# Axial attention block: 192 channels as 128 and side-by-side tails of 64, one softmax for both time tiles, time weights set apart by DMA, MLP output a step later

**Profiler page.** One profiled execution on the slowest core, in us unless ns is written; L12 is line 12 of the kernel. 1 busy time (PEld: TensorE's weight loads), 2 busy tenths in 40 slices (PEclk: granted clock), 3 DMA queues, 4 the chain that ended last, 5 costly groups with the idle time before them and its releaser, 6 DMA issues.

```text
span 2146.9 us, 53727 instructions
## 1 busy us (share of the span) xinstructions
PE 1995.1 (93%) x19008; PEld 1629.1 (76%) x19008; DVE 1466.0 (68%) x3240; ACT 1258.9 (59%) x2758; POOL 593.6 (28%) x929
## 2 busy tenths in 40 slices
PE   6798999999999899999989889999999987999997
PEld 3566788888776688888876668888877666788876
DVE  4799866565579966666468986656558984656562
ACT  2555566667555466666655556666655544565653
POOL 4434222222233322222123422222223431222220
PEclk8899999999999999999999999999999989899998
DMA  2110000000020000000002000000002002000100
GB/s 67 37 46 26 16 17 11 7 11 4 9 56 25 23 21 11 8 7 11 5 15 58 25 20 17 11 7 11 4 9 57 22 24 71 8 7 11 40 12 12
DMA packets 54192, 46.28 MB, mean 22 GB/s; under 512 B 6684, under 2 KB 53284, under 8 KB 54056
## 3 DMA queue, kind: packets, MB, share of 16 engines
q1 hardware_dynamic: 53864, 44.47, 7.5%
q0 software_dynamic: 192, 0.02, 0.0%
HBM read 16.16 MB, written 3.15 MB: 9 GB/s over the span
## 4 chain that ended last, share of the span: by engine, by line
PE 63%; issue 16%; DVE 9%; POOL 7%; ACT 4%; DMA 1%; POOLq 0%; DVEq 0%; ACTq 0%; SPq 0%
PE ps L589 14%; PE ps L598 11%; PE ps L575 7%; PE ps L471 6%; PE ps L518 6%; PE ps L450 4%; POOL kbd L1120 4%; PE ps L495 4%; PE ps L528 3%; PE ps L557 3%; PE ps L481 3%; POOL p L1127 2%; DVE ptt L812 2%; DVE mx L773 1%; ACT kbd L941 1%
## 5 line engine op out<-in xcount | busy, mean ns | idle before, releaser
L786 DVE TENSOR_REDUCE sm<-p 128x12 f32<-128x384 f32 (+1 forms) x256 | 192.4, 751 | 398.3 <-ACT p L967 394.4
L589 PE MATMUL ps<-x,w 97*128 97x256 f32 (+1 forms) x1536 | 351.4, 383 | 7.7 <-ACT gt L999 6.0
L589 PEld LDWEIGHTS ps<-x,w 97*128 97x128 f32 (+1 forms) x1536 | 288.7, 191 | 60.1 <-ACT gt L999 9.6
L967 ACT ACTIVATE p<-p 128x384 f32<-128x384 f32 (+1 forms) x256 | 175.2, 684 | 221.8 <-DVE p L778 220.3
L812 DVE STREAM_TRANSPOSE ptt<-p 32x384 f32<-32x384 f32 x512 | 290.8, 568 | 7.0 <-POOL p L1127 1.6
L598 PE MATMUL ps<-w,gt 128*128 128x192 f32 x1536 | 264.5, 329 | 1.3 <-ACT gt L999 0.7
L598 PEld LDWEIGHTS ps<-w,gt 128*128 128x128 f32 x1536 | 248.1, 190 | 6.0 <-ACT gt L999 3.0
L518 PE MATMUL ps<-kbd,q 64*32 64x128 f32 (+1 forms) x4608 | 229.4, 321 | 23.2 <-DVE p L778 18.3
L1120 POOL TENSOR_SCALAR kbd<-k,mask 128x256 f32<-128x256 f32 x512 | 237.8, 483 | 15.0 <-PE ps L518 10.6
L773 DVE TENSOR_REDUCE mx<-ps 128x12 f32<-128x384 f32 (+1 forms) x256 | 191.6, 748 | 45.5 <-PE ps L518 38.3
L778 DVE TENSOR_TENSOR p<-ps,mx 128x384 f32<-128x384 f32 (+1 forms) x256 | 194.0, 758 | 20.3 <-DVE mx L773 0.2
(11 more groups left out here) (90 smaller groups left out, 3318.7 us busy)
## 6 DMA issues: line engine op xcount, KB each, us to landing
stage<-xt_all SPq DMA_DIRECT2D x64, 192.0 KB, 2.6
stage<-ot_all SPq DMA_DIRECT2D x64, 192.0 KB, 2.6
w<-in_L_conv_W SPq DMA_DIRECT2D x8, 576.0 KB
h<-in_x SPq DMA_DIRECT2D x8, 384.0 KB, 6.5
xt_all<-in_x SPq DMA_DIRECT2D x1, 3072.0 KB, 13.4
out<-h SPq DMA_DIRECT2D x16, 192.0 KB, 2.0
wv_t<-in_L_conv_Wv_t SPq DMA_DIRECT2D x4, 144.0 KB, 2.3
wv_s<-in_L_conv_Wv_s SPq DMA_DIRECT2D x4, 144.0 KB
```

What stands on the lines that cost most here:

```text
L589: mm = pe.matmul(bank((Y0, Y1)[j % 2], m * GTOK, (m + 1) * GTOK), w1[0:rows, c, (2 * j + m) * P:(2 * j + m + 1) * P], x3[0:rows, c, :], st ...
L786: dve.tensor_reduce(sm[:, :], pr[g.u][t][:, 0:HEADS * seq].rearrange("p (h k) -> p h k", h=HEADS), AX.X, ALU.add).then_inc(sum_done, 1)
L967: act.activation(pr[g.u][t][:, 0:cols], pr[g.u][t][:, 0:cols], ACT.Exp).then_inc(exp_done, 1)
```

**Starting point.**

- median of 3 runs: 2143.98 us (2143.5 to 2147.17)
- profiled execution: 2148.66 us, span 2146.9 us, granted TensorE clock 0.971
- TensorE products (PE): busy 1995.1 us, 93%
- TensorE weight loads (PEld): busy 1629.1 us, 76%
- VectorE (DVE): busy 1466.0 us, 68%; of it the time transposes (L812) 290.8
- ScalarE (ACT): busy 1258.9 us, 59%; of it kbd copies (L941) 198.6
- GpSimd (POOL): busy 593.6 us, 28%
- DMA packets: 54192, 46.28 MB

**Reference program.**

```python
# x: (2, 32, 64, 192) f32: B=2, T=32 times, L=64 places, D=192 channels; 12 heads of 16; FFW=768
h = group_norm(x, 32 groups)
for l in range(4):
    y = layer_norm(h) * scale_t + bias_t                  # attention over the 32 times
    h = h + softmax(q(y) k(y)^T / 4 over T) v(y) @ Wo_t + bo_t
    y = layer_norm(h) * scale_s + bias_s                  # attention over the 64 places
    h = h + softmax(q(y) k(y)^T / 4 over L) v(y) @ Wo_s + bo_s
    y = layer_norm(h) * scale_2 + bias_2
    h = h + gelu(y @ W1 + b1) @ W2 + b2                   # 192 -> 768 -> 192
return x + h
```

**Modification.**

- Every contraction over 192 normalised channels is one product over 128 rows and a tail of 64 rows. The tails of a group's two tiles lie in opposite halves of the rows, in one 128-column block, with the tail weights stored in both halves.
- Columns are 128 per product instead of 256 in the projections of queries and keys and in the MLP's first product; b1 is added by ScalarE inside GELU, which runs in six calls of 2x128 columns instead of three of 512.
- The last four heads' keys (k4, kbd4) hold both tiles in 128 columns, and GpSimd spreads them.
- Time phase: both tiles' scores lie side by side and pass through one softmax; VectorE turns all in one 128x768 transpose, and four DMAs put the 32-row blocks into `ptt`.
- The time phase's weights times values run two steps after the softmax, the MLP's second product one step after the first, into bank O0; the space softmax of tile 1 ends a step later.
- Weight loads move in part to ScalarE's queue, the scales to SyncE's; layer loops are unrolled by four.

```diff
+def tail(t): return slice((GT - 1 - t) * TAIL, (GT - t) * TAIL)
+def half(t): return slice(t * QROWS, (t + 1) * QROWS)
...
-                    for j in range(2):
-                        for c in range(2):
-                            mm = pe.matmul(bank(X1, j * GTOK, (j + 1) * GTOK), wqk[kind][0:CH, c, j * P:(j + 1) * P],
-                                           src[0:CH, c, :], start=(c == 0), stop=(c == 1))
...
+            def qk_main(g):
+                for m in range(3):
                     for t in range(GT):
+                        pe.matmul(bank(X0 + t, m * P, (m + 1) * P), wqk[g.kind][:, m * P:(m + 1) * P],
+                                  source(g)[:, t * P:(t + 1) * P], start=(m == 0), stop=False, skip_group_check=True)
+
+            def qk_tail(g):
+                for m in range(3):
+                    for t in range(GT):
+                        mm = pe.matmul(bank(X0 + t, m * P, (m + 1) * P), wqk_tail[g.kind][tail(t), m * P:(m + 1) * P],
+                                       source(g)[tail(t), GTOK:GTOK + P], start=False, stop=True,
+                                       skip_group_check=True)
+                mm.then_inc(qk_mm, 1)
+
+            def v_main(g, fresh):
+                for t in range(GT):
+                    pe.matmul(v_bank(g, t), source(g)[:, t * P:(t + 1) * P], wv[g.kind][:, :], start=fresh, stop=False,
+                              skip_group_check=True)
+            def v_tail(g):
+                for t in range(GT):
+                    mm = pe.matmul(v_bank(g, t), source(g)[tail(t), GTOK:GTOK + P], wv_tail[g.kind][tail(t), :],
+                                   start=False, stop=True, skip_group_check=True)
...
+            def scores_time(g):
+                for pair in (((0, 0), (0, 1)), ((1, 0), (1, 1)), ((0, 2), (1, 2))):
+                    for s in range(TSEQ):
+                        for t, j in pair:
+                            mm = score(g, t, j, s, T, S_TIME + block_at(t, j) * (QUAD * T))
...
+            def weights_v_time(g, prev_proj):
+                pe.wait_ge(s_ptt, (g.N + 1) * (16 * TSEQ))
+                for t in range(GT):
+                    for c in range(2):
+                        for e in range(2):
+                            for j in range(3):
+                                mm = pe.matmul(o.rearrange("p (s q) -> p s q", s=TSEQ), vt[g.w][:, t, p, e, :],
+                                               ptt[:, :, at:at + T], start=(e == 0), stop=(e == 1))
...
+            def mlp_main(g, proj, new, end):
+                for m in range(MT):
+                    for t in range(GT):
+                        pe.matmul(hidden(m, t), w1[:, m * P:(m + 1) * P], x3[:, t * P:(t + 1) * P],
+                                  start=m in (0, 4), stop=False, skip_group_check=True)
+            def mlp_tail(g, blocks):
+                for m in blocks:
+                    for t in range(GT):
+                        mm = pe.matmul(hidden(m, t), w1_tail[tail(t), m * P:(m + 1) * P], x3[tail(t), GTOK:GTOK + P],
+                                       start=False, stop=True, skip_group_check=True)
...
-                for s in range(TSEQ):
-                    sl = slice(s * T, (s + 1) * T)
-                    ins = dve.transpose(ptt[t][sl, :, sl], pr[g.u][t][sl, 0:HEADS * T].rearrange("p (h k) -> p h k", h=HEADS))
+                dve.transpose(pr[g.u][1][:, :], pr[g.u][0][:, :]).then_inc(ptc_done, 1)
...
+            def set_apart(g):
+                sp.wait_ge(ptc_done, g.N + 1)
+                for s in range(TSEQ):
+                    rows = slice(s * T, (s + 1) * T)
+                    sp.dma_start(ptt[rows, s, :], pr[g.u][1][rows, :]).then_inc(s_ptt, 16)
...
+            def step(s):
+                early = s.old2_t and s.old_s
                 if s.mlp:
+                    out_projection_space(s.mlp)
+                if early:
+                    weights_v_time(s.old2, s.prev_proj)
                 if s.old_s:
+                    turn_weights(s.old, 0, before)
+                if s.new:
+                    qk_main(s.new)
+                    if s.new.apart:
+                        v_main(s.new, True)
+                    qk_tail(s.new)
+                    if s.new.apart:
+                        v_tail(s.new)
+                if s.now_s:
+                    scores_space(s.now, 0)
+                if s.now_t:
+                    scores_time(s.now)
+                if s.old_s:
+                    weights_v_space(s.old, 0)
+                if s.old2_t and not early:
+                    weights_v_time(s.old2, s.prev_proj)
                 if s.proj:
+                    out_projection_time(s.proj)
...
+                    turn_mlp(s.mlp)
+                if s.end:
+                    turn_end(s.end, s.new)
                 if s.old_s:
+                    turn_weights(s.old, 1, None)
+                late = s.new and not s.new.apart
                 if s.mlp:
+                    mlp_main(s.mlp, s.proj, s.new, s.end)
+                if late:
+                    v_main(s.new, not s.mlp)
+                if s.proj:
+                    turn_space(s.proj, s.old, s.old2)
+                if s.mlp:
+                    mlp_tail(s.mlp, range(4))
+                if late:
+                    v_tail(s.new)
+                if s.mlp:
+                    mlp_tail(s.mlp, range(4, MT))
+                if s.now_s:
+                    scores_space(s.now, 1)
                 if s.old_s:
+                    weights_v_space(s.old, 1)
+                if s.down:
+                    mlp_down(s.down, s.proj, s.old2_t)
```

More of the change, by code:

```diff
@@ L47 @@
 CH = D // 2
+TAIL = D - P
 PAIRS = HEADS // 2
@@ L67, in apart, with tail, half, quad_at @@
     eng.nop(nofuse=True)
+def tail(t):
+    return slice((GT - 1 - t) * TAIL, (GT - t) * TAIL)
+def half(t):
+    return slice(t * QROWS, (t + 1) * QROWS)
+def quad_at(t, j):
+    return ((1, 2, 0), (0, 1, 2))[t][j]
+def block_at(t, j):
+    return ((1, 3, 0), (2, 4, 5))[t][j]
 class Group:
[L74 to L77, removed]
+    def __init__(self, l, kind, i, c, stride=4):
+        self.l, self.kind, self.c, self.u, self.w = l, kind, c, c % 2, c % 4
+        self.n = i * stride + c
+        self.half = i * (stride // 2) + c // 2
         self.N = l * GROUPS + self.n
+        self.first = isinstance(l, int) and l == 0
         self.last_layer = isinstance(l, int) and l == LAYERS - 1
-        self.opening = isinstance(l, int) and l == 0 and kind == "t" and self.c in (0, 1)
+    def has(self, d):
+        return not (self.first and self.kind == "t" and self.c < d)
+    @property
+    def apart(self):
+        return self.kind == "t" and 5 <= self.c <= GROUPS - 2
     @property
@@ L103, in __init__ @@
     def __init__(self, l, i, k):
[L104 to L110, removed]
+        self.next, self.new, self.now, self.old, self.old2 = (self.attention(l, i, k + d) for d in (2, 1, 0, -1, -2))
+        self.coming, self.proj, self.prev_proj = (self.row(l, i, k - GROUPS + d) for d in (3, 2, 1))
+        self.mlp, self.down, self.end_row = (self.row(l, i, k - GROUPS + d) for d in (-2, -3, -4))
+        self.end = None if isinstance(l, int) and l == LAYERS - 1 else self.end_row
+        opening = isinstance(l, int) and l == 0 and k + 1 < GPB // 2
+        self.opening = [Group(INIT, "s", 0, GPB + 2 * (k + 1) + j, 2) for j in range(2)] if opening else []
         self.new_t, self.new_s = (self.of(self.new, kind) for kind in "ts")
@@ L132, in row, with layer, all_layers @@
         return Group(l, "s", i, n) if 0 <= n < GROUPS else None
-HEAD = 3
-PAIRED = 5
-def layer(eng, l, step):
+HEAD = 5
+ROUNDS = 2
+def layer(eng, l, step, before=None):
     for phase in (0, GROUPS):
-        with eng.Fori(0, PAIRED) as i:
-            for k in (HEAD, HEAD + 1):
+        if before:
+            before(l, phase)
+        with eng.Fori(0, ROUNDS) as i:
+            for k in range(HEAD, HEAD + 4):
                 step(Step(l, i, phase + k))
-        for k in range(HEAD + 2 * PAIRED, GROUPS + HEAD):
+        for k in range(HEAD + 4 * ROUNDS, GROUPS + HEAD):
             step(Step(l, 0, phase + k))
-def all_layers(eng, step):
+def all_layers(eng, step, before=None):
     for k in range(-1, HEAD):
@@ L154, in all_layers @@
     with eng.Fori(0, LAYERS - 1) as l:
-        layer(eng, l, step)
-    layer(eng, LAYERS - 1, step)
+        layer(eng, l, step, before)
+    layer(eng, LAYERS - 1, step, before)
 def build(nc, x, w, out):
@@ L230, in build @@
         s_stage = [sem(f"stage{u}_loaded") for u in range(2)]
+        s_ostage = [sem(f"ostage{u}_loaded") for u in range(2)]
         s_const = sem("constants_ready")
@@ L305, in _ @@
                 sp.dma_start(h[:, j * PT:(j + 1) * PT, :], xr[:, j * PT:(j + 1) * PT, :]).then_inc(s_x[j], 16)
-            def load_time_weights(l):
-                load_qkv(sp, "t", l, s_wt)
-            load_time_weights(0)
+            names = ("ln_t_scale", "ln_t_bias", "ln_s_scale", "ln_s_bias", "ln2_scale", "ln2_bias")
```

(128 more changed lines are left out.)

723 lines of the change are left out of this document (332 added, 391 removed).

**Predicted.** The prediction took TensorE, busy 1995.1 of 2146.9 us, to bound the kernel. Savings in products and old waits of about 245 us, against 40 us of new waits, gave 1940 us, range 1860 to 2060.

**After the run.** The kernel now needs 3.1% more time.

The changed kernel takes 2212.9 us (median of 4 runs, 2208.71 to 2215.9) against 2145.57 us for the kernel before in the same comparison: ratio 1.0313, 95% interval 1.0288 to 1.0337. It is 3.1% slower; 1940 us was forecast.

A forecast was written before the change was run, and what follows sets the result against it.

The forecast's parts named there:

- TensorE bounds the kernel, so the sum is one of its products: Whole kernel: TensorE is busy 1995.1 of 2146.9 us, its products following almost without a gap, so time is its slots' sum.
- The prices of the products: TensorE: a 256-column product takes 0.47 us, a 192-column one 0.37, a 128-column one with fresh weights 0.27.
- tails of 64 rows in opposite halves: 192-channel contractions: tails in opposite row halves write different banks and overlap, so a pair counts as one product.
- queries and keys: Projections of queries and keys: 2.84 us become 2.46, times 128 groups, 48 us less.
- The MLP's first product: MLP up: 5.67 us become 4.92, times 64, 48 us less.
- The values: Values' projection: four slots of 0.37 us become three, 47 us less.
- the weights times values in the time phase: Time phase: alternating 32-wide strips instead of adding twice in one saves a quarter of 147.9, an estimated 35 us.
- the time scores: Time phase: scores go from four waves to three, a quarter of 88.4, 22 us less.
- Against it I set 40 us of new waits: Whole pipeline: small GELU calls, smaller copies and the DMA setting weights apart cost 40 us of new waits.
- VectorE was not the limit: VectorE loses three quarters of its turning work (290.8 us before); that alone is worth only the waits for it.
- Of the waits, 29.5 us for the turned weights go: TensorE's waits: the 29.5 us for the turned weights go, with some 15 us of others.
- The named way to the slower side: Tail pairs do not overlap; with 60 us of new waits the kernel takes about 2225 us; chance of slower 0.08.

**Why the prediction was wrong.**

**What happened.** The kernel became 3.1% slower (2212.9 against 2145.57 us) although TensorE, which was busy 93% of the time, was busy 131 us less. Its idle time grew by 192 us. The main cause is new waits of TensorE, above all for ScalarE (38 us before, 169 after), mostly in the steps where the pipeline changes over between time and space phase, and the half clock that follows them. Shown by removal: with the weights loaded once ahead of the layers, so that ScalarE issues no weight DMAs inside them (layers 2 to 4 then compute with the weights of layer 1), and the values' product moved to banks of its own wherever the MLP leaves them free, the kernel took 2146.4 us, ratio 1.0012 (0.9997 to 1.0027). Those two take back the whole loss against the kernel before. They do not bring the forecast gain. (A layer is worked on as 16 time groups and then 16 space groups; "time groups 5 to 7" stands for the time from TensorE's first product of queries and keys for time group 5 to that for time group 8.)

**The size of the miss.** The forecast was 200 us less of products and, with 45 us of old waits gone and 40 new ones, 5 us less of waiting. Measured were 131 us less busy and 192 us more idle. So 197 us of the miss are waits and 69 are products. Of the 192 us, 109 lie in time groups 3 to 7 and from time group 15 to space group 2 of the four layers (46 us idle before, 155 after), 31 in time groups 0 to 2, where the space phase still drains, and 38 in space groups 3 to 14.

**"TensorE bounds the kernel, so the sum is one of its products."** Right before the change, wrong after. The engine was busy 84% of the changed span. A sum of product times holds only as long as every copy, norm and issue still fits behind the products, and the shorter products left less to hide behind. In the steady space steps (groups 3 to 14 of the second layer) the work fell by 18 us and the time by 4.6; the rest became waits, over the whole kernel 51.5 us for ScalarE's copy of the MLP's input and 40.9 for the norm ahead of it (1.7 and 11.7 before). No run was made on these.

**The prices of the products.** Right where the pipeline is steady. In time groups 8 to 14 of the second layer TensorE's busy time fell by 11.3 us, and the forecast's terms give 11.5 for seven groups; in space groups 3 to 14 it fell by 17.9 against 18.0. Single terms were off: tails of 64 rows in opposite halves do overlap, six 128-column tails take 0.94 us, 0.31 a pair, where 0.27 was assumed, and queries and keys went from at least 2.92 us to 2.44 (2.46 forecast). The MLP's first product went from 5.36 to 4.71 us (5.67 to 4.92 forecast). The values gained 0.15 us a group instead of 0.37 (1.46 to 1.31), the weights times values in the time phase 16 us instead of 35 (147.9 to 131.4), and the time scores 27 instead of 22. The 69 us are missing where the phases change over: in the second layer the three stretches there (time groups 3 and 4, 5 to 7, and time 15 to space 2) have shorter products at a lower clock (0.75 to 0.83), and their busy time rose by 3.3 us.

**"Against it I set 40 us of new waits."** This is the step that failed. The prediction listed small GELU calls, small copies and the DMA, and gave them one number that no row carried; the idle time grew by 192 us instead of falling by 5. It left out three things.

- *Weight loads on ScalarE's queue.* In the second layer 21 issues in a row take 13.9 us, hold the keys' copy back for 10.6 us after its input is complete, and TensorE waits 9.94. With all weights loaded once, the part of the layer around them (time groups 5 to 7) fell from 142.1 to 103.9 us over four layers and the kernel from 2212.9 to 2183.8. That run also took the transfers away; issues and transfers were not told apart. The kernel before issues its loads from SyncE, which has no copies behind them. The Trainium skill, "DMA: Bandwidth & Descriptors", section "Issuing engines are not separate DMA queues", says that issuing from several engines saves only the sequencer's time to start a DMA, "usually small relative to the DMA itself". The trace agrees: an issue comes to 0.66 us here, and the weight loads on this queue take a median of 1.8 to 7.2 us from issue to landing where the profile has it. What counted was who waited behind the issues.
- *Queries, keys and values in the same two banks.* With MLP work in the step, it fills the wait for ScalarE's copy; without it TensorE stands (4.88 us in one such step). Giving the values other banks took the end of the space phase (time groups 3 and 4) from 114.8 to 92.5 us over four layers, and the kernel to 2200.9. At the start of the space phase (time group 15 to space group 1) the same edit gained nothing (215.0 to 216.8), and moving the projection and the norm ahead of the scores there made it worse (236.0, and the kernel 2229.3): the wait for the norm fell from 46.3 to 19.8 us, and four others rose by 35. Cutting one wait let the next stand.
- *The clock.* The mean granted clock is 0.929 against 0.971. With levels of 1.2 and 2.4 GHz that is 314 us of the span at the lower one against 125 (twice the missing share times the span). Six products that take 1.60 us took 2.93 after the wait of 9.94 us. Idle products (128x128, result unused) put into the waits at both ends of the space phase, with no wait removed, took the kernel to 2167.4 us, 45 us faster, and the clock where that phase starts from 0.79 to 0.98; 28 of the 45 us came off in the parts that got them. The Trainium skill, "TensorE: Matmul & The Clock Gate", section "HAM oscillation — how this bites in real kernels", describes waits that put TensorE back to half rate and counts the penalty as the time at that rate times a half. By that rule the change would cost 95 us in clock, an estimate and an upper one, since part of that time was waiting anyway. By the same rule the idle products (mean clock 0.961) would give back 73, also an estimate; 45 were measured, so the trace agrees in kind.

**"VectorE was not the limit."** "Of the waits, 29.5 us for the turned weights go": they did not. The wait for VectorE's transposes (29.5 us) became a wait for the DMA that sets the weights apart (30.0 us). But VectorE's own work fell from 1466.0 to 1243.9 us, and in one place the product savings needed that: in time groups 8 to 14 of the second layer VectorE was busy 56.9 of 60.6 us, and the stretch now takes 49.3, with VectorE busy 29.5. With its old work there it could not have gone below 56.9. This is the one stretch where nothing else got in the way; it gained 43 us over four layers (241.8 to 198.9).

**The named way to the slower side** was tail pairs that do not overlap, at 2225 us. The time is near that by luck: the pairs overlap, and its 60 us of new waits were also too few. (One of its terms is 5 us off: 56 us for queries and keys is by a price of 0.273 us, 52 us for the MLP by 0.27.)

**What stays open.** Where the space phase starts (time group 15 to space group 2), the second layer still took 65.1 us with idle products, at nearly the full clock, against about 51 before (56.3 less the 5 us by which the kernel before issues its projections later in the step). The values in other banks and the projection ahead of the scores took none of it. The new waits of the steady space steps, 13 us in the second layer, were not touched by any run. The weights loaded once and the values in other banks gained some 25 us more together than the sum of each alone; half of that is in one stretch where the clock was higher, and the reason was not isolated.

**What to carry to other kernels.**

When a change shortens the products of an engine that is 93% busy, cost the steps where the pipeline fills and drains by themselves: there the products no longer cover the copies, and each wait may also halve the clock of what follows. Keep runs of DMA issues off an engine whose copies others wait for, and keep one step's products out of one another's banks where no other work fills the gap. An engine that is not the limit at the old pace can be the limit at the new one, so hold each engine's busy time in a stretch against the time forecast for it. A few idle products in a known wait are a cheap test of how much of a loss is clock.

**What was not expected of the hardware.**

- More work made the kernel faster: 45 us (2212.9 to 2167.4) by idle 128x128 products in waits of 2 to 5 us, the granted clock where the space phase starts rising from 0.79 to 0.98.
- A DMA issue on ScalarE took mostly 0.3 to 0.6 us of it; 21 in a row took 13.9 us and held back a copy that was ready for 10.6 us.
- A pair of 64-row f32 products side by side cost a little more than one full product. By the durations of the rows it is 0.31 us at 128 columns against 0.27 (1.60/6), and 0.49 us at 192 columns against 0.41 (0.82/2); from the start of one group of rows to that of the next, which does not depend on where a product is taken to end, 0.26 against 0.24 at 128 columns. It overlaps, but not for nothing.
